# Attention with top-64 selection: index units by halves, first index data loaded one stage earlier, and a wider check

## The chip, the cores and the metric

One Trainium2 chip, one of its cores. The time is device microseconds of one execution of the whole program. Each number of the traces comes from one profiled execution.

## The reference

Input x is 4 batches of 2048 rows of 256. A feed-forward block, an attention block and the feed-forward block again are each added to x. What the change touches is the attention's choice of keys (4 index heads of 64, top 64):

```python
iq = (x @ w_iq.T + b_iq).reshape(B, S, IDX_HEADS, IDX_DIM)
ik = x @ w_ik.T + b_ik
iw = x @ w_iw.T + b_iw
head_scores = relu(einsum('bqhd,bkd->bhqk', iq, ik))
index_scores = einsum('bhqk,bqh->bqk', head_scores, iw)
_, top_idx = top_k(index_scores, 64)
mask = zeros((B, S, S), bool).at[..., top_idx].set(True)
logits = einsum('bqd,bkd->bqk', Q, K) * scale + where(mask, 0.0, -inf)
attn_out = einsum('bqk,bkd->bqd', softmax(logits), V)
```

## The kernel before

Three stages follow one another, with a barrier between them: `ffn_project_phase` (first feed-forward block and all projections, 16 groups of 512 rows, results stored to memory), `attention_phase` (64 tiles of 128 queries, 16 to a batch, against 2048 keys) and `ffn_phase`. All are written by hand: each engine runs its own list of instructions, and semaphores alone order them across engines.

A tile's index scores are made in eight units, one for each index head and half of the keys (`UNITS`, L1206). Unit n on TensorE (`score_unit`, L1436) is four matmuls of 512 keys into one of two PSUM halves, so it waits for relu n-2 (`relu_set`). ScalarE's `relu` (L1542) empties it, and `weight` (L1549) scales heads 2 and 1. POOL's `weigh` adds heads 3, 2, 1 and a tie term into `u` by halves (L1645 to L1658); VectorE's `scores` adds head 0 (L1689). VectorE then takes the eight largest of each of 64 groups of 32 keys (`group_best`, L1697, 64 instructions), the eight largest of all fourth to eighth ranks (L1703, copied at L1705), and in eight rounds the 64th largest of the first three ranks and these (`threshold_round`, L1714, L1716, L1712). ScalarE counts candidates against this threshold (`count_candidates`, L1571), writes `left`, which keys stay out (L1567), and turns the count, summed by TensorE (L1480), into a flag (`check_result`, L1576). VectorE reads the flag (`checked`, L1735); if it is set, it selects again by 16 passes over all 2048 scores.

A tile's softmax comes one tile later and its output two: `logits` on TensorE (four banks of 512 keys, two PSUM banks in turn), `mask` on VectorE (L1751, L1752), exponentials on ScalarE (L1560), then for each quarter transposes (TensorE L1447), `high` (ScalarE L1556), `low` (VectorE L1681) and `values` (TensorE). `tile` of each engine fixes in which order these steps of two or three tiles stand. SP issues the loads (`tile` in its block, L1303 to L1358) and waits ahead of each until its buffer is free, so a load stands behind those ahead of it in the list. `load_ik` brings a batch's index keys (1 MB), `load_iq` a tile's index queries (256 KB), `load_k` and `load_v` the keys and values (4.2 MB each a batch). All of these are in one buffer each; only qT has two.

## Time and profile before

| | us |
|---|---|
| median of 3 runs | 2674.55 (2671.84 to 2677.54) |
| the profiled execution | 2676.97 |
| its span, first to last instruction | 2675.1 |
| TensorE, VectorE, ScalarE, POOL busy | 2470.2, 2117.2, 1740.3, 1380.0 |
| mean granted clock of TensorE | 0.972 |

Busy time is the time in which an engine executed; TensorE's matmuls overlap, so its busy share is no share of its peak. In a timeline a row is one instruction or a run of equal ones, and what stands in brackets is the idle time of the engine before it and who ended it. The granted clock is 1.00 at 2.4 GHz and 0.50 at 1.2 GHz. Line numbers are those of the kernel before.

### The profile page before, as it was taken

Reading aid. Unit: us, or ns where it says so; the run is one execution under the profiler, and the core shown is the slowest. Engines: PE = TensorE matmul, PEld = TensorE weight load, DVE = VectorE, ACT = ScalarE, POOL = GpSimd, SP = SyncE. Lnnn points to the kernel's source line nnn. Section 1 sums busy time; section 2 is a strip of 40 time slices with the busy share of each in tenths; the row PEclk is TensorE's granted clock in tenths of the full one; section 3 lists DMA queues with packets and bytes.
Section 4 is the critical chain, followed back from the end, with each engine's and each line's share of the span. In section 5 each row is a group of like instructions: output and inputs, shape, how many; then the busy total and the mean of one; then the engine's idle time right before and its main releaser. Section 6 shows DMA issues by size and latency. Waiting matters only on the chain. (4 is left out here: it accounts for less than half of the span.)

```text
span 2675.1 us, 52310 instructions
## 1 busy us (share of the span) xinstructions
PE 2470.2 (92%) x14188; PEld 2046.9 (77%) x14188; DVE 2117.2 (79%) x8901; ACT 1740.3 (65%) x2193; POOL 1380.0 (52%) x1292
## 2 busy tenths in 40 slices
PE   4999999999649999999999999999999996999999
PEld 3788788887537887778888778887787874888888
DVE  4677877777438999889999899998999994666665
ACT  2445546455347888788888788887888882443433
POOL 0043232332467777777878687777877770000000
PEclk7999999999879999999999999999999998999999
DMA  3164655756751111251111421112411111112121
GB/s 96 56 177 129 177 152 151 188 135 172 197 175 45 47 47 47 52 172 47 47 47 47 152 83 47 47 47 70 159 49 48 47 40 34 56 63 65 60 63 48
DMA packets 231290, 239.60 MB, mean 90 GB/s; under 512 B 43856, under 2 KB 176976, under 8 KB 230736
## 3 DMA queue, kind: packets, MB, share of 16 engines
q1 hardware_dynamic: 231248, 239.10, 31.8%
q8 instruction: 19, 0.31, 0.0%
q14 instruction: 23, 0.19, 0.0%
HBM read 142.43 MB, written 96.60 MB: 89 GB/s over the span
## 5 line engine op out<-in xcount | busy, mean ns | idle before, releaser
L1542 ACT ACTIVATE relus<-zp 128x1024 f32<-128x1024 f32 x512 | 510.4, 1022 | 163.2 <-PE zp L1436 160.5
L1436 PE MATMUL zp<-ik,iq 128*128 128x512 f32 x2048 | 547.0, 405 | 73.3 <-DMA iq<-iq_scratch 68.1
L1436 PEld LDWEIGHTS zp<-ik,iq 128*128 128x128 f32 x2048 | 382.8, 192 | 160.0 <-issue 59.4
L1697 DVE MAX8 cand<-sc 128x8 f32<-128x32 f32 x4096 | 401.8, 191 | 0.0
L1650 POOL TENSOR_TENSOR u<-u,tie 128x512 f32<-128x512 f32 x256 | 327.3, 1300 | 10.7
L1658 POOL TENSOR_TENSOR u<-u,relus 128x512 f32<-128x512 f32 x256 | 328.7, 1307 | 1.1 <-ACT relus L1549 1.1
L1654 POOL TENSOR_TENSOR u<-u,relus 128x512 f32<-128x512 f32 x256 | 326.8, 1299 | 0.0
L1549 ACT ACTIVATE relus<-relus,iwp 128x1024 f32<-128x1024 f32 x256 | 295.2, 1153 | 21.4 <-DMA iwp<-iw_scratch 9.6
L1421 PE MATMUL op<-v,pTh 128*128 128x256 f32 x1024 | 304.3, 297 | 1.5 <-DVE pTl L1681 0.7
L1423 PE MATMUL op<-v,pTh 128*128 128x256 f32 x1024 | 286.1, 279 | 0.0
L1422 PE MATMUL op<-v,pTl 128*128 128x256 f32 x1024 | 285.9, 279 | 0.0
L1421 PE MATMUL lp<-kT,qT 128*128 128x512 f32 x512 | 220.5, 431 | 20.7 <-DVE mx L1752 17.3
L1689 DVE SCALAR_TENSOR_TENSOR sc<-relus,iwd,u 128x1024 f32<-128x1024 f32 x128 | 162.5, 1307 | 65.6 <-ACT relus L1542 46.1
L1752 DVE CUSTOM_DVE_ANT_0 pr<-lp,left 128x512 f32<-128x512 f32 x256 | 176.5, 690 | 47.0 <-issue 47.0
L1093 POOL TENSOR_TENSOR vec<-mvc,epsilon 128x4 f32<-128x4 f32 x16 | 4.5, 283 | 397.0 <-DVE mvc L1122 397.0
L1421 PEld LDWEIGHTS op<-v,pTh 128*128 128x128 f32 x1024 | 192.8, 188 | 17.2 <-DVE pTl L1681 12.6
L1556 ACT ACTIVATE pTh<-pt 128x512 fp32r<-128x512 f32 x256 | 152.0, 594 | 81.5 <-PE pt L1447 81.5
L1422 PE MATMUL lp<-kT,qT 128*128 128x512 f32 x512 | 203.5, 397 | 0.0
L1423 PE MATMUL lp<-kT,qT 128*128 128x512 f32 x512 | 202.7, 396 | 0.0
L1422 PEld LDWEIGHTS op<-v,pTl 128*128 128x128 f32 x1024 | 193.3, 189 | 2.7
L1423 PEld LDWEIGHTS op<-v,pTh 128*128 128x128 f32 x1024 | 192.7, 188 | 0.0
L1644 POOL TENSOR_TENSOR gate<-ones 128x1 f32<-128x1 f32 x128 | 26.1, 204 | 318.9 <-ACT relus L1542 283.2
(202 smaller groups left out, 6518.9 us busy)
## 6 DMA issues: line engine op xcount, KB each, us to landing
iq<-iq_scratch SPq DMA_DIRECT2D x128, 256.0 KB, 3.9
qT<-qT_scratch SPq DMA_DIRECT2D x64, 256.0 KB, 3.8
kT<-kT_scratch SPq DMA_DIRECT2D x64, 256.0 KB, 4.7
v<-v_scratch SPq DMA_DIRECT2D x32, 512.0 KB, 9.3
xaa<-in_x SPq DMA_DIRECT2D x16, 512.0 KB, 3.4
xra<-in_x SPq DMA_DIRECT2D x16, 512.0 KB, 6.2
csa<-in_cs_t SPq DMA_DIRECT2D x16, 512.0 KB, 6.2
x_scratch<-xoa SPq DMA_DIRECT2D x16, 512.0 KB, 5.4
```

Source lines behind the costliest of these rows:

```text
L1421: pe.matmul(to, lh, rh, start=start, stop=False)
L1422: pe.matmul(to, ll, rh, start=False, stop=False)
L1423: return pe.matmul(to, lh, rl, start=False, stop=stop)
L1436: ins = pe.matmul(zp[:, n % 2, k * KN:(k + 1) * KN], iq[:, part, head, :], ik[:, keys], start=(part == 0), stop=(part == 1))
L1542: act.activation(relus[:, head, keys], zp[:, n % 2, :], ACT.Relu).then_inc(relu_set, 1)
L1549: act.activation(relus[:, head, keys], relus[:, head, keys], ACT.Copy, scale=iwp[:, head:head + 1]).then_inc(weighted, 1)
L1650: pool.tensor_tensor(u[:, ks], u[:, ks], tie[:, k * KN:(k + 1) * KN], ALU.add).then_inc(pool_step, 1)
L1654: pool.tensor_tensor(u[:, ks], u[:, ks], relus[:, 2, ks], ALU.add).then_inc(pool_step, 1)
L1658: ins = pool.tensor_tensor(u[:, ks], u[:, ks], relus[:, 1, ks], ALU.add)
L1689: dve.scalar_tensor_tensor(sc[:, keys], relus[:, 0, keys], iwd[:, 0:1], u[:, keys], ALU.mult, ALU.add).then_inc(s_set, 1)
L1697: n = step(dve.max(ranks[:, g, :], quads[:, g // (BLOCK // GRP), g % (BLOCK // GRP), :, :]))
L1752: dve.tensor_tensor_reduce(out=pr[:, keys], in0=lp[:, n % 2, :], in1=left[:, keys], scale=SCALE, scalar=TAKEN, op0=ALU.subtract, op1=ALU.m ...
```

## The change

The units go by halves: all four heads of half 0, then those of half 1, and the lists of TensorE, ScalarE and VectorE are ordered anew around them. Index keys are loaded and waited for by halves; half 0 of the next batch when four units of the last tile are done. Keys, queries and both copies of the weights of the first tile have their buffers outside the stage and are loaded at the end of the first stage. The first tile's half 0 is weighed on VectorE, half 1 on POOL. POOL adds whole halves instead of two pieces. VectorE takes one more maximum, the eight largest of the eighth ranks, and the count sees them too. The diff, cut to its core:

```diff
+NSEEN = NCAND + 1 + 8
...
-SURPLUS = float(P * (NCAND + 1 - 8 - 7))
+SURPLUS = float(P * (NSEEN - 8 - 7))
...
+        w.iwd = sb(outer, nc, "iwd", [P, IH])
+        w.ik_loaded = [sem(outer, nc, f"att_ik{half}_loaded") for half in range(2)]
+        w.iq_loaded = sem(outer, nc, "att_iq_loaded")
+        w.iwp_loaded = sem(outer, nc, "att_iwp_loaded")
...
+            def load_first_index():
+                for half in range(2):
+                    for part in range(2):
+                        sp.dma_start(f32(w.ik[part * ID:(part + 1) * ID, half * HALF:(half + 1) * HALF]),
+                                     d.ik[part, :, half * HALF:(half + 1) * HALF]).then_inc(w.ik_loaded[half], 16)
+                    if half == 0:
+                        for a in range(2):
+                            sp.dma_start(f32(w.iq[a * ID:(a + 1) * ID, :, :, :]),
+                                         d.iq[0:1, :, :, :, :].rearrange("t part d h q -> (t d) part h q")
+                                         ).then_inc(w.iq_loaded, 16)
+                for t, loaded in ((w.iwp, w.iwp_loaded), (w.iwd, w.iwd_loaded)):
+                    sp.dma_start(t[:], d.iw[:, 0:1, :].rearrange("p t h -> p (t h)")).then_inc(loaded, 16)
...
+            load_first_index()
             store_projected(NG - 2)
             store_projected(NG - 1)
...
-    UNITS = [(3, 0), (2, 0), (1, 0), (3, 1), (2, 1), (1, 1), (0, 0), (0, 1)]
+    UNITS = [(head, half) for half in range(2) for head in (3, 2, 1, 0)]
...
-            def load_ik(b):
-                row = at(b * SEQ)
+            def load_ik(b, half):
+                row = at(b * SEQ + half * HALF)
                 if positive(b):
-                    sp.wait_ge(z_done, at(b * TB * NU))
+                    sp.wait_ge(z_done, at(b * TB * NU - NU + (half + 1) * (NU // 2)))
                 for part in range(2):
-                    sp.dma_start(f32(ik[part * ID:(part + 1) * ID, :]),
-                                 d.ik[part, :, bass.ds(row, SEQ)]).then_inc(ik_loaded, 16)
+                    sp.dma_start(f32(ik[part * ID:(part + 1) * ID, half * HALF:(half + 1) * HALF]),
+                                 d.ik[part, :, bass.ds(row, HALF)]).then_inc(ik_loaded[half], 16)
...
                     if j == TB - 2:
-                        load_ik(b + 1)
+                        load_ik(b + 1, 0)
                     load_iq(i + 2)
+                    if j == TB - 2:
+                        load_ik(b + 1, 1)
...
-            load_ik(0)
-            load_iq(0)
-            load_iwp(0)
-            load_iwd(0)
...
                 if n == 0:
                     pe.wait_ge(iq_loaded, (i + 1) * 32)
-                    pe.wait_ge(ik_loaded, (i // TB + 1) * 32)
+                if n % (NU // 2) == 0:
+                    pe.wait_ge(ik_loaded[half], (i // TB + 1) * 32)
                 if not isinstance(i, int) or i > 0 or n > 1:
...
                     score_unit(i + 1, 0)
                     score_unit(i + 1, 1)
-                if not first:
-                    logits(i - 1, 1 - parity, (2,))
-                if more > 1:
                     score_unit(i + 1, 2)
                 if not first:
-                    logits(i - 1, 1 - parity, (3,))
+                    logits(i - 1, 1 - parity, (2, 3))
+                if more > 1:
+                    score_unit(i + 1, 3)
                 if more > 0:
                     logits(i, parity, (0,))
                 if more > 1:
-                    score_unit(i + 1, 3)
                     score_unit(i + 1, 4)
                 if not first:
...
+                if more > 1:
+                    score_unit(i + 1, 6)
+                if not first:
                     transposes(i - 1, 2)
                 if more > 1:
-                    score_unit(i + 1, 6)
                     score_unit(i + 1, 7)
...
                 act.wait_ge(thr_set, i + 1)
-                act.activation(marks[:], cand[:, 0:NCAND + 1], ACT.Sign, bias=best[:, 7:8], scale=-1.0,
...
                 if more > 1:
                     relu(i + 1, 4)
-                    weight(i + 1, 2, 1)
+                    relu(i + 1, 5)
                 if not first:
                     high(i - 1, 1)
                 if more > 1:
-                    relu(i + 1, 5)
-                    weight(i + 1, 1, 1)
+                    weight(i + 1, 2, 1)
+                    relu(i + 1, 6)
                 if not first:
                     high(i - 1, 2)
                 if more > 1:
-                    relu(i + 1, 6)
-                    relu(i + 1, 7)
+                    weight(i + 1, 1, 1)
                 if not first:
                     high(i - 1, 3)
+                if more > 1:
+                    relu(i + 1, 7)
...
             pool.wait_ge(const_set, 3)
...
-            def weigh(i):
+            pool.tensor_scalar(tie[:], u[:, HALF:SEQ].bitcast(I32), TIE, 0.0, ALU.mult, ALU.add).then_inc(const_set, 3)
+            def weigh(i, halves=(0, 1)):
...
-                        pool.tensor_tensor(u[:, ks], u[:, ks], tie[:, k * KN:(k + 1) * KN], ALU.add).then_inc(pool_step, 1)
+                    pool.tensor_tensor(u[:, keys], u[:, keys], tie[:], ALU.add).then_inc(pool_step, 1)
                     pool.wait_ge(weighted, i * 4 + half * 2 + 1)
-                    for k, ks in enumerate(pieces):
-                        pool.wait_ge(pool_step, n + 2 + k)
-                        pool.tensor_tensor(u[:, ks], u[:, ks], relus[:, 2, ks], ALU.add).then_inc(pool_step, 1)
+                    pool.wait_ge(pool_step, n + 2)
+                    pool.tensor_tensor(u[:, keys], u[:, keys], relus[:, 2, keys], ALU.add).then_inc(pool_step, 1)
                     pool.wait_ge(weighted, i * 4 + half * 2 + 2)
-                    for k, ks in enumerate(pieces):
-                        pool.wait_ge(pool_step, n + 4 + k)
-                        ins = pool.tensor_tensor(u[:, ks], u[:, ks], relus[:, 1, ks], ALU.add)
-                    ins.then_inc(u_set, 1)
-                    n += 5
+                    pool.wait_ge(pool_step, n + 3)
+                    if len(halves) == 1:
+                        pool.wait_ge(u_set, 1)
+                    pool.tensor_tensor(u[:, keys], u[:, keys], relus[:, 1, keys], ALU.add).then_inc(u_set, 1)
+                    n += 3
                 pool.sem_clear(pool_step)
             pool.wait_ge(const_set, 6)
-            weigh(0)
+            weigh(0, halves=(1,))
             with pool.Fori(1, NT) as i:
...
                 dve.wait_ge(u_set, i * 2 + half + 1)
-                dve.wait_ge(relu_set, i * NU + 6 + half + 1)
+                dve.wait_ge(relu_set, i * NU + UNITS.index((0, half)) + 1)
...
                 dve.wait_ge(dve_step, n)
-                return step(dve.tensor_copy(cand[:, NCAND:NCAND + 1], cand[:, 7:8]))
+                dve.tensor_copy(cand[:, NCAND:NCAND + 1], cand[:, 7:8]).then_inc(dve_step, 1)
+                steps[0] += 1
+                return step(dve.max(cand[:, NCAND + 1:NSEEN], cand[:, NALL - NGRP:NALL]))
...
+            def weigh_first_half():
+                keys = slice(0, HALF)
+                dve.wait_ge(const_set, 6)
+                dve.wait_ge(iwp_loaded, 16)
+                dve.wait_ge(relu_set, UNITS.index((3, 0)) + 1)
+                dve.memset(dve_gate[:, 0:1], 0.0)
+                dve.scalar_tensor_tensor(u[:, keys], relus[:, 3, keys], iwp[:, 3:4], tie[:],
+                                         ALU.mult, ALU.add).then_inc(first_step, 1)
+                dve.wait_ge(first_step, 1)
+                dve.wait_ge(weighted, 1)
+                dve.tensor_tensor(u[:, keys], u[:, keys], relus[:, 2, keys], ALU.add).then_inc(first_step, 1)
+                dve.wait_ge(first_step, 2)
+                dve.wait_ge(weighted, 2)
+                dve.tensor_tensor(u[:, keys], u[:, keys], relus[:, 1, keys], ALU.add).then_inc(u_set, 1)
...
-                    checked(i - 1, other)
-                    mask(i - 1, (0,))
                     dve.wait_ge(cnt_set, i)
                 dve.wait_ge(s_set, 2 * i + 2)
                 dve.memset(dve_gate[:, NKN:NKN + 1], 0.0)
-                group_best(mine, range(0, 7))
+                group_best(mine, range(0, 12))
+                if before > 0:
+                    checked(i - 1, other)
+                    mask(i - 1, (0, 1))
+                group_best(mine, range(12, 26))
+                if before > 0:
+                    mask(i - 1, (2,))
                 if before > 1:
                     output(i - 2, inverse)
                 if before > 0:
-                    mask(i - 1, (1,))
-                group_best(mine, range(7, 23))
-                if before > 0:
-                    mask(i - 1, (2, 3))
+                    mask(i - 1, (3,))
                     negative_maximum(i - 1)
-                group_best(mine, range(23, 32))
-                group_best(mine, range(32, 52))
-                n = group_best(mine, range(52, 64))
+                group_best(mine, range(26, 32))
+                n = group_best(mine, range(32, 64))
                 n = best_of_later_ranks(n)
                 if before > 0:
                     low(i - 1, 0)
                 n = threshold_round(0, n)
                 n = threshold_round(1, n)
+                n = threshold_round(2, n)
                 if before > 0:
                     low(i - 1, 1)
-                n = threshold_round(2, n)
                 n = threshold_round(3, n)
...
+            weigh_first_half()
             tile(0, 0, before=0)
```

## Rows read from the trace of the kernel before

**Rows 1.** Busy time (PE, PEld, DVE, ACT, POOL) in attention, then clock, DMA, GB/s
```profile
736.00:2250.00 1514.00, 1410.24 (x7808) 1151.98 (x7808) 1323.84 (x7039) 1230.92 (x1408) 1137.11 (x1028) 0.98 0.24 70
```

**Rows 2.** L1571, the count: ns min/median/max, first and last start in us
```profile
L1571 ACT ACTIVATE marks<-cand,best x64: 465/467/468, 787.1 to 2225.6; 128x201 uint8<-128x201 f32 x64
```

**Rows 3.** Timeline of ScalarE, undisturbed tile: start us, us, operation, idle before
```profile
1815.82 0.60 ACT L1556 ACTIVATE pTh<-pt 128x512 fp32r<-128x512 f32 x1 [0.82 <-PE pt L1447]
1816.48 0.47 ACT L1571 ACTIVATE marks<-cand,best 128x201 uint8<-128x201 f32 x1
...
1819.04 0.25 ACT L1576 ACTIVATE redo<-pt,due 1x1 int32<-1x1 f32 x1
1820.24 1.95 ACT L1542 ACTIVATE relus<-zp 128x1024 f32<-128x1024 f32 x2 [0.95 <-PE zp L1436]
```

**Rows 4.** Timeline of VectorE, the tile before and the same tile
```profile
1794.98 2.58 DVE L1689 SCALAR_TENSOR_TENSOR sc<-relus,iwd,u 128x1024 f32<-128x1024 f32 x2
...
1803.07 0.69 DVE L1752 CUSTOM_DVE_ANT_0 pr<-lp,left 128x512 f32<-128x512 f32 x1 [0.23 <-issue]
...
1803.87 3.93 DVE L1697 MAX8 cand<-sc 128x8 f32<-128x32 f32 x41
1807.84 0.49 DVE L1703 MAX8 cand<-cand 128x8 f32<-128x320 f32 x1
...
1816.08 0.37 DVE L1712 MAX8 best<-cand 128x8 f32<-128x200 f32 x1
...
1817.32 2.48 DVE L1689 SCALAR_TENSOR_TENSOR sc<-relus,iwd,u 128x1024 f32<-128x1024 f32 x2
1820.47 0.06 DVE L1751 MEMSET dve_gate<- 1x1 f32 x1 [0.66 <-ACT redo L1576]
```

**Rows 5.** Timeline of TensorE, the same tile
```profile
1818.93 2.10 PE L1436 MATMUL zp<-ik,iq 128*128 128x512 f32 x8
1821.27 0.50 PE L1421 MATMUL lp<-kT,qT 128*128 128x512 f32 x1 [0.23 <-DVE mx L1752]
```

**Rows 6.** Timeline of POOL, the same tile and the one before
```profile
1792.73 2.55 POOL L1658 TENSOR_TENSOR u<-u,relus 128x512 f32<-128x512 f32 x2
...
1814.90 2.53 POOL L1658 TENSOR_TENSOR u<-u,relus 128x512 f32<-128x512 f32 x2
```

**Rows 7.** Timeline of ScalarE, counts on either side of the third batch change
```profile
1838.67 0.47 ACT L1571 ACTIVATE marks<-cand,best 128x201 uint8<-128x201 f32 x1
...
1868.16 0.47 ACT L1571 ACTIVATE marks<-cand,best 128x201 uint8<-128x201 f32 x1
```

**Rows 8.** Timeline of SP's DMA issues at the third batch change
```profile
1836.27 1.22 SPq L1303 DMA_DIRECT2D ik<-ik_scratch  x2
1837.75 1.35 SPq L1330 DMA_DIRECT2D iq<-iq_scratch  x2
```

**Rows 9.** Timeline of TensorE at the third batch change
```profile
1846.19 3.77 PE L1436 MATMUL zp<-ik,iq 128*128 128x512 f32 x8 [5.03 <-DMA iq<-iq_scratch]
```

**Rows 10.** Busy time in the stretch of that batch change
```profile
1843.64:1865.80 22.16, 19.38 (x83) 15.50 (x84) 14.27 (x93) 15.14 (x17) 15.69 (x15) 0.85 0.14 35
```

**Rows 11.** Timeline of SP's DMA issues at the start of the attention stage
```profile
736.29 1.17 SPq L1303 DMA_DIRECT2D ik<-ik_scratch  x2
...
759.29 1.25 SPq L1330 DMA_DIRECT2D iq<-iq_scratch  x2
```

**Rows 12.** Timeline of TensorE at the start of the stage
```profile
745.95 4.71 PE L1436 MATMUL zp<-ik,iq 128*128 128x512 f32 x12 [28.95 <-DMA iq<-iq_scratch]
...
772.07 5.27 PE L1436 MATMUL zp<-ik,iq 128*128 128x512 f32 x12 [12.81 <-DMA iq<-iq_scratch]
```

**Rows 13.** Timeline of POOL at the start of the stage
```profile
737.55 1.04 POOL L1632 TENSOR_SCALAR tie<-tie_i 128x1024 f32<-128x1024 int32 x1 [0.18 <-POOL tie_i L1630]
```

**Rows 14.** Timeline of VectorE at the start of the stage
```profile
767.84 1.28 DVE L1689 SCALAR_TENSOR_TENSOR sc<-relus,iwd,u 128x1024 f32<-128x1024 f32 x1 [6.03 <-POOL u L1658]
```

**Rows 15.** Waits of SP's queue, whole span (us in total, times, longest)
```profile
SPq L390 <- POOL iqla L691: 147.7, 16, 21.6
```

More of the change, by code:

```diff
@@ L1219, in attention_phase @@
         v = buf("v", [P, 2, TB, D], FP32R)
[L1220 to L1221 removed]
+        ik, iq = w.ik, w.iq
         qT = buf("qT", [P, 2, 2, DC, P], FP32R)
[L1223 to L1224 removed]
+        iwp, iwd = w.iwp, w.iwd
         x1t = buf("x1t", [P, D])
@@ L1286, in attention_phase @@
         pool_step = count("pool_step")
+        first_step = count("first_step")
         const_set = count("const_set")
@@ L1629, in _ @@
             pool.memset(due[:], SURPLUS).then_inc(const_set, 1)
-            pool.iota(tie_i[:], [[1, HALF]], base=0, channel_multiplier=0).then_inc(const_set, 1)
+            pool.iota(u[:, HALF:SEQ].bitcast(I32), [[1, HALF]], base=0, channel_multiplier=0).then_inc(const_set, 1)
             pool.wait_ge(const_set, 3)
-            pool.tensor_scalar(tie[:], tie_i[:], TIE, 0.0, ALU.mult, ALU.add).then_inc(const_set, 3)
-            def weigh(i):
+            pool.tensor_scalar(tie[:], u[:, HALF:SEQ].bitcast(I32), TIE, 0.0, ALU.mult, ALU.add).then_inc(const_set, 3)
+            def weigh(i, halves=(0, 1)):
                 pool.wait_ge(iwp_loaded, (i + 1) * 16)
                 n = 0
-                for half in range(2):
+                for half in halves:
                     keys = slice(half * HALF, (half + 1) * HALF)
```

23 lines of the change are left out of this document (9 added, 14 removed).

## Prediction

> **What bounds the kernel now.** I read the stretches first: the attention stage, about 736 to 2250 us of 2675, holds 57% of the span, and in it TensorE is busy 93% and VectorE 87% [rows 1]. Nothing outside it changes but eight loads, so only this stage can move. Next its rhythm. Each of the 64 query tiles has one count of candidates on ScalarE; the 64 starts run from 787.1 to 2225.6 [rows 2], 22.83 us apart on average. An undisturbed tile takes 22.17 us (the operations of one tile in rows 3 to 6 come back after that time). 63 such intervals would be 1396.7 us, 41.8 less than the 1438.5 that passed. In the timeline 11.1 of the 41.8 lie in the first two intervals, 21.7 in the three tiles in which the batch changes (one of them lasts 29.49 us [rows 7], the others 29.3 and 29.4), and 9.0 in the six tiles behind those, in which keys and values of the new batch are loaded.
>
> In an undisturbed tile no engine is full; a ring of waits sets 22.17 us. Count from the end of the last threshold round on VectorE, 1816.45 [rows 4]. ScalarE's count, left and redo end at +2.84 [rows 3]. VectorE has finished both score halves at +3.35, but its mask 0 starts at +4.02, 1.18 us after the redo flag [rows 4]; of these 1.18 us it idles 0.66. TensorE starts index unit 0 at +2.48, ScalarE its relu at +3.79 and TensorE the logits of bank 2 at +4.82, held by mask 0 [rows 3, 5]. Mask 3 waits for the logits of bank 3 and starts at +8.79 (1803.07 one period on; it idles 0.23 before it) [rows 4]. From there VectorE runs without a wait to the next threshold: 22.17 - 8.79 = 13.38 us.
>
> **Batch change.** The index keys of the next batch (1 MB) are issued when all eight units of the old tile are done, and the index queries behind them [rows 8]. TensorE idles 5.03 us [rows 9]; its next eight matmuls take 3.77 us where eight take 2.10 in the tile before [rows 5, 9], and the granted clock of the tile is 0.85 [rows 10], that is, part of it at 1.2 GHz after the idle time. New: half 0 of the keys is issued when four units are done, some 9 us before the last (+9.7 and +19.3 in the order below); the queries then follow the last unit as in any tile, and half 1 behind them has until unit 4. In an undisturbed tile the queries arrive in time without a visible wait [rows 5]. So the whole excess goes: 29.49 - 22.17 = 7.3, about 7.2 for each of three, 21.5 us. If the queries came late behind something else, the idle time would return in part: bound below 9, bound above 21.7. I take 21.5, since the ordinary tile is the nearest row. The two extra DMA issues ahead of the tile's qT and iwp loads cost SP 1.2 us (two of them take 1.17 [rows 8]) in three tiles; qT and iwp are needed later than that, so 0. The 9.0 us behind the batch changes stay: their loads are unchanged.
>
> **Start of the stage.** Now SP issues the first keys at 736.29 and TensorE starts at 745.95 [rows 11, 12]. With the loads in the stage before, TensorE waits only for the constant that POOL ends at 738.59 [rows 13]: 7.2 us earlier. VectorE's own weighing of half 0 (three operations of about 1.3 us, as the score operation [rows 14]) replaces 8.8 us of POOL work ahead of half 1, so the second score half, now at 767.84 after 6.03 us of waiting for POOL, comes some 9 us earlier. But tile 1 starts when its index queries arrive, 772.07 after 12.81 us of waiting [rows 12]; they are issued at 759.29 [rows 11] behind 8.4 MB of keys and values. The 1.3 MB now loaded earlier are 13% of the 10.2 MB that moved in these 35.8 us, 4.6 us; the most is the 7.2 us by which everything before shifts. I take 6.5, nearer the upper end since a fixed latency is saved too. The gain of VectorE's weighing is then hidden: the next thing late is the transfer of tile 1's queries. The moved loads cost SP about 4.7 us of issue (eight DMAs at nearly 0.6) ahead of the stores of the last two row groups. The first store of a group waits for POOL in any case, 147.7 us in 16 groups, 9.2 on average [rows 15], and the stage can end only with the last group's stores. Cost 0; the bound above is the 4.7 us, if a delayed store holds an engine.
>
> **The undisturbed tile.** Steps in the new order, same zero. Unit 2 now stands ahead of the logits of bank 2 and needs relu 0. Relu 0 can't start before +3.79 (TensorE's unit 0), so it ends at +4.81; unit 2 starts at +4.87, bank 2 at +5.80 (a unit of four takes 0.93), bank 3 at +7.18. Before, the order bank 2, unit 2, bank 3 from +4.82 brought bank 3 to the same +7.2. So mask 3 stays at about +8.76. Two conditions. ScalarE's relu 7 now stands between high 3 and the count; with high 3 at -0.6 relative to the threshold [rows 3] relu 7 ends at about +0.75 and redo at +3.6, just inside +3.79. And VectorE: scores to +3.35, a step of about 0.1 for its own result, twelve group maxima (0.093 each, from 41 in 3.93 us [rows 4]) to +4.6. The redo flag is there; the 1.18 us that follow the flag run partly beside the queued maxima as they now run beside the scores. Mask 0 at about +5.0, 14 maxima, masks 1 and 2 and the output reach mask 3 at +8.6. So TensorE's chain still ends last. Behind mask 3 there are 38 group maxima for 41 (-0.28) and one new maximum over 64 (between 0.09, a maximum over 32, and 0.49, one over 320 [rows 4]; by its width 0.13): 13.23 for 13.38. The second low part moves behind a third threshold round; transposes 2 then start some 0.7 us later, but high 2 is just ready when low 2 wants it, +0 to 0.15. Together 21.99 for 22.17: 0.18 less, over 58 tiles 10 us. Its bounds are a full 0.7 us of idle saved on VectorE with the chain on TensorE following (0.45 per tile, 26 us) and the losses among the rivals.
> POOL: half 1 starts after relu 4 at about +14.4, where POOL now comes free at about +14.2; three whole-half additions for six half ones are equal (2.53 for two [rows 6]). It ends at about +23.3, the scores of half 1 need it at +24.0. Cost 0. The eight more candidates in the count are 4% of a 0.47 us operation: 0. The wider check could start a new selection; one would cost about 37 us (sixteen passes over 2048 by widths, from 0.49 for 320 [rows 4]). I counted on the reference's inputs: of 8192 queries none has eight of its top 64 in one group of 32, the most is seven. So none starts.
>
> **Sum.** 21.5 + 6.5 + 10 = 38 us. The profiled execution took 2676.97 (span 2675.1 and 1.9 around it), so 2639; the median of the runs is 2674.55, 2.4 lower, so 2636.5, forecast 2637.
>
> **Rivals.**
> - POOL holds VectorE. In one tile in two the scores start 0.30 us before POOL's last pair ends, and the pair of score operations takes 2.58 instead of 2.48 [rows 4, 6]: 0.1 lost. In the new order POOL ends at +1.3 in the new tile, 0.5 after the scores could start. If they can't overlap at all, VectorE's own chain ends last, and the tile settles at 22.18: the 10 us are gone, 2647. Chance 0.13.
> The Trainium skill states this rule (SBUF — State Buffer, Who interferes with whom): a VectorE instruction with two SBUF inputs and a GpSimd instruction that reads SBUF contend, and the second fully blocks until the first ends. The 0.1 us for 0.30 of overlap speaks for less than that.
> - The flag's 1.18 us begin only when the twelve maxima are done. Mask 0 comes 0.7 later, mask 3 at +9.3, the tile takes 22.45 instead of 21.99: 28 - 16 = 12 us gained, 2662. Against it: today 0.5 of the 1.18 lie beside the scores [rows 4]. Chance 0.1.
> - The tile gets shorter than worked out, since a mask's wait shrinks with the ring: 2620 or less. Chance 0.13.
> - The batch change keeps its idle time in part, or the start is held by stores (the change doesn't do what it says): 2655. Chance 0.08.
> - Slower: ScalarE. Relu 7 and high 3 now precede the count. Redo, relu 0, unit 2 and both logits shift one for one once relu 7 ends later than +0.95; slack 0.2. Should high 3 fall behind by a further 1 us through the later low 1, the tile takes 22.85, +0.68 over 58 tiles = 39, against 28: 2686. It decides from a tile of 22.65 on. For it: ScalarE waits for transposes 3 already (0.82 [rows 3]). Chance 0.09.
> - The forecast, tile between 21.85 and 22.15, 2628 to 2646: 0.47.
>
> **Range and chances.** 2616 to 2668 leaves out the slower case and the far ends of the shorter one. About 0.2% is what a measurement can tell from no change. Faster 0.86, within 0.2% 0.05 (the far ends of the second and fourth rival), slower 0.09.
>
> **What would show it.** Batch changes: no TensorE wait for keys or queries, no clock at 1.2 GHz there, tile of 22 us; if a wait of a few us stays, the queries are late. Start: first index matmul near 738.7, tile 1's near 765.5. Undisturbed tile: the interval between counts (22.0; 22.18 is the POOL rival, 22.45 the flag, 22.8 ScalarE), the idle time before mask 0 and mask 3, and the end of relu 7 against the threshold. An interval above 22.65 makes the forecast wrong in sign; one below 21.8 makes it too careful.

## The result, and the profile after

The kernel with the change takes 2658.76 us (median of four runs, 2656.30 to 2662.23) against 2674.93 for the kernel before: a ratio of 0.9941, 95% interval 0.9923 to 0.9959, or 16.2 us less. The forecast was 2637, 37.5 us less. The profiled execution took 2662.23, the longest of the four, with a span of 2660.1 (15.0 less than before) and a mean granted clock of 0.976 (0.972 before).

The count of candidates on ScalarE, one for each tile, answers to [rows 2] (nanoseconds of one, first and last start):

```profile
L1589 ACT ACTIVATE marks<-cand,best x64: 461/473/477, 778.1 to 2209.5; 128x209 uint8<-128x209 f32 x64
```

The first count comes 9.0 us earlier and the last 16.1. If the intervals between them are sorted, the span's 15.0 us come apart as follows:

| part of the span | before | after | change | forecast |
|---|---|---|---|---|
| start of the span to the first count | 787.1 | 778.1 | -9.0 | -6.5 |
| first three intervals | 77.7 | 79.9 | +2.2 | -0.2 |
| three tiles in which the batch changes | 88.2 | 66.6 | -21.6 | -21.5 |
| two tiles behind each of those | 142.0 | 145.1 | +3.1 | -1 |
| the other 51 tiles | 1130.7 (22.17 each) | 1139.9 (22.35 each) | +9.2 | -9 |
| last count to the end | 449.5 | 450.6 | +1.1 | 0 |

Two of the three terms came as worked out, the start after the shift that is taken out below; the third, the undisturbed tile, has the wrong sign. Of the 9.2 us of the 51 tiles 1.0 is the very last interval (21.88 before, 22.86 after).

**The batch change.** SP's issues, TensorE and ScalarE's counts at the third batch change (the columns are those of [rows 7] to [rows 9]):

```profile
1814.40 1.20 SPq L1322 DMA_DIRECT2D ik<-ik_scratch  x2
...
1823.37 1.35 SPq L1349 DMA_DIRECT2D iq<-iq_scratch  x2
1824.90 1.17 SPq L1322 DMA_DIRECT2D ik<-ik_scratch  x2
```

```profile
1828.29 2.10 PE L1454 MATMUL zp<-ik,iq 128*128 128x512 f32 x8
```

```profile
1826.50 0.47 ACT L1589 ACTIVATE marks<-cand,best 128x209 uint8<-128x209 f32 x1
...
1848.65 0.48 ACT L1589 ACTIVATE marks<-cand,best 128x209 uint8<-128x209 f32 x1
```

Half 0 of the keys is issued 9 us ahead of the queries. The 5.03 us of waiting [rows 9] are gone, eight matmuls take 2.10 and not 3.77, and the tile takes 22.15 us instead of 29.49 [rows 7]. Busy time, clock and DMA in that tile and in the whole attention stage (columns as in [rows 1, 10]):

```profile
733.00:2233.00 1500.00, 1409.67 (x7808) 1143.63 (x7808) 1358.05 (x7108) 1196.53 (x1408) 1083.59 (x639) 0.98 0.24 69
1826.50:1848.65 22.15, 21.81 (x123) 17.63 (x123) 21.12 (x111) 18.68 (x23) 17.04 (x11) 1.00 0.28 70
```

In the stage TensorE is busy 94% and VectorE 91%, for 93% and 87%. The granted clock of the tile is 1.00, so 2.4 GHz throughout, where it was 0.85 behind the 5.03 us of idle time [rows 9, 10].

**The start.** TensorE's first index matmuls, those of tile 1, and POOL's constant (for [rows 12, 13]):

```profile
735.69 4.55 PE L1454 MATMUL zp<-ik,iq 128*128 128x512 f32 x12 [21.31 <-POOL tie L1651]
...
762.25 6.09 PE L1454 MATMUL zp<-ik,iq 128*128 128x512 f32 x16 [14.05 <-DMA iq<-iq_scratch]
```

```profile
734.60 1.04 POOL L1651 TENSOR_SCALAR tie<-u 128x1024 f32<-128x1024 int32 x1 [0.18 <-POOL u L1649]
```

POOL's constant starts 2.95 us earlier than before (737.55 [rows 13]): the first stage of the kernel ended that much sooner. Without this shift the first matmul would be at 738.6 (forecast 738.7) and tile 1's at 765.2 (forecast 765.5), and the first count comes 6.0 us earlier (forecast 6.5). The 3.0 us of the first stage belong to no step of the change; in the kernels below POOL's first operation of attention lies between 731.8 and 735.2, and in the kernel before at 736.3, with no order by whether the eight loads are in the first stage. So 3 of the 15 us that the profiled execution gained came by chance, as far as the runs tell.

**The undisturbed tile.** Timelines of one tile, ScalarE, VectorE, TensorE and POOL (for [rows 3] to [rows 6]):

```profile
1601.60 1.02 ACT L1560 ACTIVATE relus<-zp 128x1024 f32<-128x1024 f32 x1
...
1604.85 0.24 ACT L1594 ACTIVATE redo<-pt,due 1x1 int32<-1x1 f32 x1
1606.14 1.94 ACT L1560 ACTIVATE relus<-zp 128x1024 f32<-128x1024 f32 x2 [1.05 <-PE zp L1454]
```

```profile
1601.48 0.37 DVE L1730 MAX8 best<-cand 128x8 f32<-128x200 f32 x1
...
1602.43 2.83 DVE L1705 SCALAR_TENSOR_TENSOR sc<-relus,iwd,u 128x1024 f32<-128x1024 f32 x2
...
1606.86 0.06 DVE L1769 MEMSET dve_gate<- 1x1 f32 x1 [0.24 <-issue]
...
1611.22 0.69 DVE L1770 CUSTOM_DVE_ANT_0 pr<-lp,left 128x512 f32<-128x512 f32 x1 [0.29 <-issue]
...
1624.12 0.37 DVE L1730 MAX8 best<-cand 128x8 f32<-128x200 f32 x1
```

```profile
1604.84 2.11 PE L1454 MATMUL zp<-ik,iq 128*128 128x512 f32 x8 [0.54 <-DMA iq<-iq_scratch]
1607.22 1.19 PE L1454 MATMUL zp<-ik,iq 128*128 128x512 f32 x4 [0.28 <-ACT relus L1560]
1608.25 0.39 PE L1438 MATMUL lp<-kT,qT 128*128 128x512 f32 x1
```

```profile
1600.58 2.39 POOL L1675 TENSOR_TENSOR u<-u,relus 128x1024 f32<-128x1024 f32 x1
```

Zero is the end of the last threshold round, 1601.48 + 0.37 = 1601.85. Unit 0 starts at +2.99 because TensorE waits 0.54 us for the index queries. From there everything follows at fixed distances: relu 0 at +4.29, unit 2 at +5.37, bank 2 at +6.40, mask 3 at +9.37, and the next threshold ends 13.27 us after mask 3, at +22.64. Redo has ended at +3.24 and mask 0 starts at +5.01, so neither ScalarE nor the flag holds this chain. The medians of 33 such tiles (the third to the thirteenth of the first three batches) are 22.17 us before and 22.33 after; the shortest after is 22.10 and the longest 22.74. The length follows the start of unit 0: the five tiles with unit 0 at +2.40 to +2.49 take 22.09 to 22.19 us, the one with +3.11 takes 22.73.

Was this wait there before? Yes, in the tile next to the one from which I worked. TensorE and ScalarE of the kernel before, one tile ahead of [rows 5] and [rows 3], threshold end at 1794.30:

```profile
1797.10 2.12 PE L1436 MATMUL zp<-ik,iq 128*128 128x512 f32 x8 [0.24 <-DMA iq<-iq_scratch]
```

```profile
1798.41 1.94 ACT L1542 ACTIVATE relus<-zp 128x1024 f32<-128x1024 f32 x2 [1.27 <-PE zp L1436]
```

There unit 0 stands at +2.80 and relu 0 at +4.11, not at +2.48 and +3.79. Over 33 tiles of before the medians are +2.79 and +4.11, and the interval is 22.13 to 22.22 all the same, but for one of 22.37 (unit 0 at +3.21): bank 2 came ahead of unit 2 and waited for mask 0, which starts at +4.05 on VectorE's own chain, so queries as late as +3.0 cost nothing. In the new order unit 2 stands in front of bank 2, and unit 2 needs relu 0, which needs unit 0, which needs the queries.

### The profile page after: what moved, and what is told of

It is laid out like the page before. It is cut to its first block and busy times, and to the rows that moved or that the text cites. A ratio compares the mean times of both kernels' runs of the same rounds, so it can differ in the third digit from the quotient of the medians.

```text
span 2660.1 us, 51950 instructions
## 1 busy us (share of the span) xinstructions
PE 2465.5 (93%) x14188; PEld 2035.1 (77%) x14188; DVE 2150.3 (81%) x8969; ACT 1705.5 (64%) x2193; POOL 1326.1 (50%) x903
## 5 line engine op out<-in xcount | busy, mean ns | idle before, releaser
L1454 PE MATMUL zp<-ik,iq 128*128 128x512 f32 x2048 | 569.1, 405 | 70.5 <-DMA iq<-iq_scratch 27.3
L1454 PEld LDWEIGHTS zp<-ik,iq 128*128 128x128 f32 x2048 | 369.1, 190 | 173.2 <-ACT relus L1560 47.0
L1670 POOL TENSOR_TENSOR u<-u,relus 128x1024 f32<-128x1024 f32 x127 | 305.3, 2404 | 18.2
L1675 POOL TENSOR_TENSOR u<-u,relus 128x1024 f32<-128x1024 f32 x127 | 304.3, 2396 | 18.2
L1667 POOL TENSOR_TENSOR u<-u,tie 128x1024 f32<-128x1024 f32 x127 | 305.7, 2407 | 10.6
L1438 PE MATMUL lp<-kT,qT 128*128 128x512 f32 x512 | 211.4, 413 | 17.6 <-DVE mx L1770 16.7
L1440 PE MATMUL lp<-kT,qT 128*128 128x512 f32 x512 | 204.0, 398 | 0.0
L1439 PE MATMUL lp<-kT,qT 128*128 128x512 f32 x512 | 202.4, 395 | 0.0
L1705 DVE SCALAR_TENSOR_TENSOR sc<-relus,iwd,u 128x1024 f32<-128x1024 f32 x128 | 179.4, 1439 | 24.7 <-POOL u L1675 21.7
```

The source lines that it names most:

```text
L1438: pe.matmul(to, lh, rh, start=start, stop=False)
L1439: pe.matmul(to, ll, rh, start=False, stop=False)
L1440: return pe.matmul(to, lh, rl, start=False, stop=stop)
L1454: ins = pe.matmul(zp[:, n % 2, k * KN:(k + 1) * KN], iq[:, part, head, :], ik[:, keys], start=(part == 0), stop=(part == 1))
L1667: pool.tensor_tensor(u[:, keys], u[:, keys], tie[:], ALU.add).then_inc(pool_step, 1)
L1670: pool.tensor_tensor(u[:, keys], u[:, keys], relus[:, 2, keys], ALU.add).then_inc(pool_step, 1)
```

## Experiments

The theory, **Q**: the undisturbed tile is as long as the arrival of the index queries makes it. They have one buffer; their load waits for the last unit of the tile before, and unit 2 ahead of bank 2 passes the delay on to mask 3 one for one. Rivals: **P**, POOL's additions hold VectorE's first score operation, and with it mask 0; or the wider check costs more than 0.13 us; or the redo flag comes too late.

### Two query buffers in the kernel after

```diff
-        ik, iq = w.ik, w.iq
+        ik, iq = w.ik, [w.iq, buf("iq1", [P, 2, IH, P], FP32R)]
...
-                if positive(i):
-                    sp.wait_ge(z_done, at(i * NU))
+                if not isinstance(i, int) or i > 1:
+                    sp.wait_ge(z_done, at(i * NU - NU))
...
                 if more > 1:
+                    load_iq(i + 2, parity)
                     if j == TB - 2:
                         load_ik(b + 1, 0)
-                    load_iq(i + 2)
...
-                    pe.wait_ge(iq_loaded, (i + 1) * 32)
+                    pe.wait_ge(iq_loaded[q], (i // 2 + 1) * 32)
```

> The changed kernel with two buffers for the index queries in turn (4 KB more in each partition), so that a tile's queries are loaded one tile earlier. Theory Q (the queries come late): in the changed kernel unit 0 starts 0.27 us after the queries land, +2.70 from the threshold in the middle, and relu 0, unit 2, both logits and mask 3 follow it. With early queries unit 0 starts behind the check at +2.4, mask 3 at about +8.77 instead of +9.08, the undisturbed tile takes about 22.0 instead of 22.33, even from tile to tile: some 18 us less, about 2640. Theory P (POOL blocks VectorE's scores): the tile stays at 22.3 and the time at 2659.

Measured: 2638.93 us, ratio 0.987 (0.9854 to 0.9887), 19.8 less than the kernel after. The counts, then TensorE and VectorE's mask 0 in an undisturbed tile whose threshold ends at 1607.84:

```profile
L1589 ACT ACTIVATE marks<-cand,best x64: 461/473/478, 779.1 to 2185.0; 128x209 uint8<-128x209 f32 x64
```

```profile
1610.22 2.14 PE L1454 MATMUL zp<-ik,iq 128*128 128x512 f32 x8
1612.62 1.20 PE L1454 MATMUL zp<-ik,iq 128*128 128x512 f32 x4 [0.26 <-ACT relus L1560]
1613.68 0.50 PE L1438 MATMUL lp<-kT,qT 128*128 128x512 f32 x1
```

```profile
1612.93 0.69 DVE L1770 CUSTOM_DVE_ANT_0 pr<-lp,left 128x512 f32<-128x512 f32 x1
```

No wait for queries is left; unit 0 stands at +2.38, unit 2 at +4.78, bank 2 at +5.84, and the intervals are 22.09 to 22.22 but for the last two (22.25, 22.93). The 51 tiles take 22.16 us on average for 22.35, so they give 0.19 us each, 9.8 us. So Q stands for what was lost: without late queries the tile is even and as short as before. It doesn't give the tile that was forecast. I had expected 22.0 us and mask 3 at +8.77; the median tile takes 22.13 and has mask 3 at +8.89. Now two waits end together in front of bank 2: unit 2 (1612.62) is through its 1.03 us, as in the kernel after, at +5.81, and mask 0, which frees the bank, ends at 1613.62 (+5.78), 0.06 us ahead of bank 2. In 25 of 33 such tiles bank 2 starts 0.06 to 0.07 us behind mask 0's end; in the kernel after it is 2 of 33.

The other half of the gain lies elsewhere. The six tiles behind the batch changes fall from 145.1 to 132.8 us, and the second interval from 27.42 to 24.77. SP's issues behind the first batch change, in the kernel after and then with two buffers:

```profile
1144.87 1.39 SPq L1349 DMA_DIRECT2D iq<-iq_scratch  x2
1146.50 4.02 SPq L1332 DMA_DIRECT2D kT<-kT_scratch  x8
...
1151.47 0.33 SPq L1357 DMA_DIRECT2D iwp<-iw_scratch  x1
```

```profile
1131.54 1.39 SPq L1349 DMA_DIRECT2D iq<-iq_scratch  x2
1133.17 4.02 SPq L1332 DMA_DIRECT2D kT<-kT_scratch  x8
...
1144.24 0.33 SPq L1357 DMA_DIRECT2D iwp<-iw_scratch  x1
```

With one buffer SP stands before the query load until the last unit is through; two quarters of the new keys, 4.02 us of issues, and POOL's index weights are queued behind it. POOL and ScalarE then wait for those weights, as the waits from 790 to 2170 us of the kernel after show (us in total, times, longest):

```profile
POOL gate L1663 <- DMA iwp<-iw_scratch: 37.5, 6, 8.2
...
PE zp L1454 <- DMA iq<-iq_scratch: 12.2, 29, 0.7
...
ACT relus L1567 <- DMA iwp<-iw_scratch: 8.4, 3, 3.4
```

With two buffers all three rows are gone from that stretch.

### Two query buffers in the kernel before

The same edit, with the load ahead of the whole keys.

```diff
+                    load_iq(i + 2, parity)
                     if j == TB - 2:
                         load_ik(b + 1)
-                    load_iq(i + 2)
```

> The kernel before with two buffers for the index queries. Theory Q: there bank 2's logits wait for mask 0 whatever unit 0 does, so the undisturbed tile stays at 22.17; at the batch changes the queries (1845.93) no longer land after the keys (1843.66), about 2.3 us less in each of three; in all about 7 us less than the kernel before. If instead the queries set the tile in the kernel before too, the tile gets shorter by 0.2 or more, 12 us or more on top.

Measured: 2649.00, ratio 0.991 (0.9893 to 0.9926), 24 us less than before where I had expected 7. The undisturbed tile is 22.13 for 22.17, as expected: in the old order the queries are no bound. (The 51 tiles take 22.15 on average, in the kernel after with two buffers 22.16: once the queries are early, the new order makes the undisturbed tile no shorter than the old one.) Batch tiles take 26.0, 26.0 and 24.4 for 29.3 to 29.5. In the third TensorE now waits only for the keys:

```profile
1824.92 2.10 PE L1436 MATMUL zp<-ik,iq 128*128 128x512 f32 x8 [2.69 <-DMA ik<-ik_scratch]
```

And the tiles behind the batch changes, 142.0 us before, take 132.8, nine less; the second interval takes 23.94 for 26.94. My expectation had left SP's list out again, and that is the larger part of the difference. This simple edit alone brings 24 us, the change under study 16.

### TensorE's order back to bank 2, unit 2, bank 3

```diff
                     score_unit(i + 1, 1)
+                if not first:
+                    logits(i - 1, 1 - parity, (2,))
+                if more > 1:
                     score_unit(i + 1, 2)
                 if not first:
-                    logits(i - 1, 1 - parity, (2, 3))
+                    logits(i - 1, 1 - parity, (3,))
```

> The changed kernel with TensorE's old order of bank 2, unit 2, bank 3, nothing else undone. Theory: mask 0 now starts at +5.05 from the threshold, behind twelve group maxima, so bank 2 starts at +5.75, unit 2 at +7.15, bank 3 at +8.1 and mask 3 at +9.65 instead of +9.08: the tile takes 22.9 us instead of 22.33, the time 30 us more, 2690; the queries no longer matter. Rival: the order of TensorE is worth nothing, since unit 2 waits for relu 0 anyway: within 5 us of the changed kernel.

Measured: 2707.82, ratio 1.013 (1.0113 to 1.0147), intervals of 23.04 to 23.11 in the undisturbed tiles. TensorE and VectorE, threshold end at about 1604.4:

```profile
1607.00 2.09 PE L1454 MATMUL zp<-ik,iq 128*128 128x512 f32 x8 [0.16 <-issue]
1610.19 0.50 PE L1438 MATMUL lp<-kT,qT 128*128 128x512 f32 x1 [1.11 <-DVE mx L1773]
```

```profile
1614.20 0.69 DVE L1773 CUSTOM_DVE_ANT_0 pr<-lp,left 128x512 f32<-128x512 f32 x1 [1.10 <-issue]
```

With mask 0 moved behind twelve maxima, bank 2 waits 1.11 us for it, unit 2 stands behind bank 2, and mask 3 comes at +9.83. The tile is even: it no longer depends on the queries. The time is 49 us above the kernel after, where I had expected 30 (mask 3 at +9.65, 22.9 a tile). So the new order of VectorE needs the new order of TensorE, and the new order of TensorE is the one that lets the queries in. The reverse, the new order of TensorE with the old one of VectorE, was not run.

### POOL's additions in pieces again

```diff
-                    pool.tensor_tensor(u[:, keys], u[:, keys], tie[:], ALU.add).then_inc(pool_step, 1)
+                    for k, ks in enumerate(pieces):
+                        pool.tensor_tensor(u[:, ks], u[:, ks], tie[:, k * KN:(k + 1) * KN], ALU.add).then_inc(pool_step, 1)
...
+                    for k, ks in enumerate(pieces):
+                        pool.wait_ge(pool_step, n + 2 + k)
+                        pool.tensor_tensor(u[:, ks], u[:, ks], relus[:, 2, ks], ALU.add).then_inc(pool_step, 1)
...
+                    for k, ks in enumerate(pieces):
+                        pool.wait_ge(pool_step, n + 4 + k)
+                        ins = pool.tensor_tensor(u[:, ks], u[:, ks], relus[:, 1, ks], ALU.add)
```

> The changed kernel with POOL's additions in two pieces of 512 as before. Theory P: a whole-half operation holds the port that VectorE's score operation needs (its first one takes 1.45 to 1.64 us instead of 1.27); pieces give that back, mask 0 comes 0.2 to 0.3 earlier, the tile takes 22.1, 12 us less than the changed kernel. Theory Q: mask 3 waits for TensorE either way, the tile stays at 22.3, the time within 3 us of the changed kernel.

Measured: 2659.47, ratio 0.9946 (0.9929 to 0.9962), as the kernel after. But this run doesn't test P. The edit stands in a first definition of `attention_phase`; the same file defines `attention_phase` again further down, with whole-half additions, and the second definition is the one that ran. POOL's row in its trace shows it, 1024 columns in one operation:

```profile
1601.26 2.38 POOL L2672 TENSOR_TENSOR u<-u,relus 128x1024 f32<-128x1024 f32 x1
```

POOL has 903 instructions, as in the kernel after (1292 in the kernel before, which adds in pieces). So the run is a second measurement of the kernel after: 2659.47 beside 2658.76. What pieces would do was not measured.

What the other traces show of P. The score operations by line (busy time, mean ns of one), before and after:

```profile
L1689 DVE SCALAR_TENSOR_TENSOR sc<-relus,iwd,u 128x1024 f32<-128x1024 f32 x128 | 162.5, 1307 | 65.6 <-ACT relus L1542 46.1 <-POOL u L1658 15.9 <-issue 0.2
```

```profile
L1705 DVE SCALAR_TENSOR_TENSOR sc<-relus,iwd,u 128x1024 f32<-128x1024 f32 x128 | 179.4, 1439 | 24.7 <-POOL u L1675 21.7 <-issue 0.2
```

The mean is over both halves. The second half never runs beside an addition of POOL and takes 1.27 us. The first half is stretched, and in a regular way: in the 33 tiles of the kernel after it ends 1.08 us behind the end of POOL's last addition, whether it started 0.37 us (then it takes 1.45) or 0.57 us (then 1.64) ahead of that end. The same 1.08 us follow where the two run side by side far longer, as in this tile behind a batch change, POOL and then VectorE's pair:

```profile
1171.72 2.39 POOL L1675 TENSOR_TENSOR u<-u,relus 128x1024 f32<-128x1024 f32 x1
```

```profile
1172.13 4.26 DVE L1705 SCALAR_TENSOR_TENSOR sc<-relus,iwd,u 128x1024 f32<-128x1024 f32 x2
```

The pair takes 4.26 us, its first operation 3.06, and POOL ends at 1174.11. In the kernel before with two buffers, where POOL is through before the scores start in 61 tiles of 64, the first half takes 1.27 us. So VectorE's first score operation waits for POOL's addition, and from POOL's end to mask 0 it is 3.93 us in the kernel after, with one query buffer or two. In the kernel after, mask 0 stays at +5.06 while the tile varies with the queries, so P is not what makes its tile long. With two buffers bank 2 starts right behind mask 0, and there P may well be part of the bound; no run takes POOL's addition out of the way, so that stays open.

### Without the eighth ranks in the check

This kernel leaves out the maximum over the groups' eighth ranks, so that its check sees 201 values.

```diff
-NSEEN = NCAND + 1 + 8
+NSEEN = NCAND + 1
...
-                dve.tensor_copy(cand[:, NCAND:NCAND + 1], cand[:, 7:8]).then_inc(dve_step, 1)
-                steps[0] += 1
-                return step(dve.max(cand[:, NCAND + 1:NSEEN], cand[:, NALL - NGRP:NALL]))
+                return step(dve.tensor_copy(cand[:, NCAND:NCAND + 1], cand[:, 7:8]))
```

> The changed kernel without the maximum over the eighth ranks and with the count over 201 candidates as before (the widened check is undone). Both theories: VectorE from mask 3 to the next threshold needs 0.13 us less (13.12 instead of 13.25), the tile 22.2 instead of 22.33, about 8 us less than the changed kernel: 2651. If the maximum is hidden, nothing changes.

Measured: 2655.79, ratio 0.9935 (0.9918 to 0.9951), 3.0 us below the kernel after by the medians and 5.9 by the spans of the profiled executions (2654.2), with intervals of the ratios that overlap. Mask 3 to the next threshold takes some 0.08 us less over 33 tiles. In the kernel after the added maximum is this row:

```profile
1638.70 0.22 DVE L1723 MAX8 cand<-cand 128x8 f32<-128x64 f32 x1
```

It ends 0.14 us after the copy in front of it (1638.63 to 1638.78), which was there before. That is the 0.13 of the forecast, times 64 tiles 8 us. Less than 8 shows in the time. In this kernel POOL's last addition ends 0.09 us later after the threshold (+1.22 for +1.13), and mask 0 comes 0.10 later (+5.16 for +5.06): what is saved behind mask 3 is in part waited for in front of mask 0. The shortest tiles are as long as in the kernel after (22.11 and 22.10). So the wider check explains no more than the sum already had.

### The batch change undone, and the early loads undone

```diff
                 if positive(b):
-                    sp.wait_ge(z_done, at(b * TB * NU - NU + (half + 1) * (NU // 2)))
+                    sp.wait_ge(z_done, at(b * TB * NU))
...
                         load_ik(b + 1, 0)
-                    load_iq(i + 2)
-                    if j == TB - 2:
                         load_ik(b + 1, 1)
+                    load_iq(i + 2)
```

> The changed kernel with the next batch's index keys loaded whole when all eight units of the old tile are done, ahead of the queries, as before (the early half is undone). Theory: this part is worth what was forecast, 7 us at each of three batch changes: the tile there takes 29.4 us again instead of 22.2, TensorE idles 5 us in it and its clock falls to 1.2 GHz; 21 us more than the changed kernel, 2680. Rival: the order by halves and the rest carry part of it, under 12 us more.

Measured over ten runs: 2674.92, ratio 1.0003 (0.9994 to 1.0013), 16.2 us above the kernel after. The third batch tile on TensorE, and its stretch (28.39 us; busy times, then clock, DMA, GB/s):

```profile
1839.88 4.80 PE L1453 MATMUL zp<-ik,iq 128*128 128x512 f32 x12 [5.08 <-DMA iq<-iq_scratch]
```

```profile
1832.99:1861.38 28.39, 23.25 (x123) 19.12 (x123) 21.18 (x112) 18.79 (x23) 17.02 (x11) 0.88 0.31 73
```

The wait is back (5.08 for 5.03 [rows 9]) and the low clock with it (0.88). The batch tiles take 27.5, 28.8 and 28.4, 84.7 us together for 66.6 in the kernel after and 88.2 before. The 16.2 us lie between the 21 expected and the rival's 12. So with the whole load the rest of the change comes to nothing: what the start gains, the ordinary tiles and those behind the batch changes lose.

```diff
-            load_first_index()
...
+            load_ik(0, 0)
+            load_ik(0, 1)
+            load_iq(0)
+            load_iwp(0)
+            load_iwd(0)
             load_q(0, 0)
```

> The changed kernel with the first tile's index data loaded at the start of the attention stage, as before. Theory: TensorE starts 7 us later, tile 1's queries land 6.8 us later, the first count comes 6 to 7 us later after the stage's start: 6 us more than the changed kernel, 2665; the first stage takes as long as with the early loads. Rival: the moved loads also lengthen or shorten the first stage (its end came 3 us earlier in the profile of the changed kernel).

Measured: 2663.94, ratio 0.9965 (0.9951 to 0.998), 5.2 above the kernel after. From POOL's first operation of the stage to the first count it takes 52.4 us for 44.7. TensorE:

```profile
741.20 6.36 PE L1444 MATMUL zp<-ik,iq 128*128 128x512 f32 x16 [28.00 <-DMA iq<-iq_scratch]
```

The early loads are worth about what the forecast gave them (6.5). POOL's first operation of attention is at 731.8 here and at 733.3 in the kernel after; as that point moves by up to 3.4 us among the changed kernels, a cost of the loads in the first stage of a us or two can't be excluded, the 4.7 of the upper bound can.

### Tile 0's first half back on POOL

```diff
-            weigh(0, halves=(1,))
+            weigh(0)
...
-            weigh_first_half()
             tile(0, 0, before=0)
```

> The changed kernel with both halves of the first tile weighed on POOL (VectorE's part undone). Theory: tile 1 starts when its queries land behind keys and values, 762 us, whoever weighs tile 0, so the part is hidden: within 2 us of the changed kernel. Rival: it is on the path, 8 us more.

Measured: 2659.93, ratio 0.9936 (0.9919 to 0.9952). The second score half of tile 0, in this kernel and then in the kernel after:

```profile
759.42 1.29 DVE L1705 SCALAR_TENSOR_TENSOR sc<-relus,iwd,u 128x1024 f32<-128x1024 f32 x1 [8.32 <-POOL u L1675]
```

```profile
754.99 1.28 DVE L1705 SCALAR_TENSOR_TENSOR sc<-relus,iwd,u 128x1024 f32<-128x1024 f32 x1 [8.56 <-POOL u L1675]
```

Counted from TensorE's first index matmul (737.56 and 735.69) the scores come 2.6 us earlier when VectorE weighs (19.3 for 21.9), where the forecast had counted the whole 8.8 us of POOL's work as saved, and the time is the same, since tile 1's queries come last at the start. To see whether it pays once they don't, the same edit was made on the next kernel.

### The version that beats both

Two query buffers, and SP's list at the start in the order of need: tile 1's queries ahead of the keys, the values last.

```diff
             load_q(0, 0)
-            load_k(0, range(NKN))
-            load_v(0)
             load_iq(1, 1)
+            load_k(0, range(NKN))
             load_iwp(1)
             load_q(1, 1)
+            load_v(0)
```

> Two buffers for the index queries, and at the start tile 1's queries loaded ahead of the keys and its weights ahead of the values. Theory: undisturbed tiles as with two buffers alone (22.14); at the start tile 1's units follow tile 0's at once, POOL starts tile 1 at about 758 instead of 765.5, the first count comes some 8 us earlier: 2631, against 2639 with two buffers alone. Rival: POOL or the values' transfer takes the place of the queries, and nothing is gained over 2639.

Measured: 2626.46, ratio 0.982 (0.9804 to 0.9837), 48 us less than before and 32 less than the kernel after, and 5 below the 2631 expected. The counts run from 768.7 to 2172.4. TensorE at the start:

```profile
734.52 4.55 PE L1454 MATMUL zp<-ik,iq 128*128 128x512 f32 x12 [20.77 <-POOL tie L1651]
...
748.00 1.17 PE L1454 MATMUL zp<-ik,iq 128*128 128x512 f32 x4 [0.99 <-ACT relus L1560]
```

The 14 us without index matmuls ahead of tile 1 are gone: its units run from 748 on at ScalarE's pace. With tile 0's first half on POOL again:

```diff
-            weigh(0, halves=(1,))
+            weigh(0)
...
-            weigh_first_half()
             tile(0, 0, before=0)
```

> Two query buffers and tile 1's queries ahead of the keys (best1), with both halves of the first tile weighed on POOL. Theory: with the queries early POOL is what comes last at the start; it would finish tile 0 about 9 us later (it ends at 753.9 in best1) and start tile 1 so much later, less the 2 us that it waits for tile 1's weights there: 7 us more than best1, 2633. Rival: 0.

Measured: 2631.19, ratio 0.9831 (0.9815 to 0.9847), 4.7 above by the medians, though the intervals of the two ratios overlap and the first count comes only 2.6 us later from the start of the stage (39.1 for 36.5). The part that was worth nothing in the kernel after is worth some 3 to 5 us here, where 7 were expected.

## Why the prediction was right or wrong

- **Batch change, start of the stage**: right. The batch tiles gave 21.6 us (worked out 21.5), and undoing the keys by halves cost 16.2 by the medians; the start gave 6.0 (6.5), and 5.2 were lost without the early loads. VectorE's weighing is hidden behind tile 1's queries, as said, but by itself it brings the second score half 2.6 us earlier and not 9; the early loads do the rest. No redo ran, and POOL came free in time.
- **The undisturbed tile**: this is the step that failed. "Relu 0 can't start before +3.79 (TensorE's unit 0)" took unit 0 at +2.48 and relu 0 at +3.79 from the tile of rows 3 and 5, and "the queries arrive in time without a visible wait" from the same row. That tile was one of the few. In the median tile of before relu 0 stands at +4.11, and after the change at +4.01, so 0.22 us later than in the sum. A further 0.11 is the matmul block behind a wait: unit 2 to bank 2 takes 1.04 us and not the 0.93 of a block in a running stream. Together 0.33: 21.99 becomes 22.33, and -0.18 a tile becomes +0.16.
- **How much of it is the queries**: two buffers give back 0.19 us a tile. The other 0.15 to the forecast's 21.99 don't come back: relu 0 is then at +3.71, 0.08 better than in the sum, but unit 2 still takes 1.04 to bank 2, bank 2 to mask 3 takes 3.06 and not 2.96 since bank 2 now starts out of a wait for mask 0, and the rest is 0.02 longer. The median tile takes 22.13, and so does the kernel before with two buffers. So the shorter tile of the forecast did not exist in this form even with the queries in time.
- **Against the whole forecast**: 15.0 us of span came for the 38 worked out. In the table the 51 tiles are 18 us worse than forecast, the tiles behind the batch changes 4, the first three intervals 2, the end 1; the start is 2.5 better, by the 3 us of the first stage that were luck.
- **"In an undisturbed tile no engine is full"**: TensorE nearly was. Busy times (PE first) in a stretch of undisturbed tiles of the kernel before, by records in which the ends of matmuls are modelled:

```profile
1209.00:1319.00 110.00, 107.46 (x606) 88.09 (x604) 102.32 (x550) 95.41 (x111) 88.02 (x80) 1.00 0.18 47
```

  That is 98%, and a tile of 22.17 us with some 21.7 us of TensorE in it has 0.5 us to give. With two buffers in the kernel after the same stretch has 108.32 us. The gain of 0.18 us a tile, and the 0.45 of its upper bound even more, would have had to come out of that half us.
- What stood around that step was right: relu 7 ends as worked out (+0.77 in the tile above, +0.75 in the sum), redo ends at +3.24 inside +3.6, mask 0 starts at +5.06 (+5.0), and mask 3 to the next threshold takes 13.25 us (13.23).
- **"The 9.0 us behind the batch changes stay: their loads are unchanged"**: they grew by 3 us, and the reason was wrong. Those tiles were not held by their loads' transfers but by SP's list, in which the new keys and POOL's weights stand behind the wait of the query load. With two buffers the excess is gone, in either kernel.
- **Rivals.** POOL holding VectorE would have given a steady 22.18. VectorE's first score operation does wait for POOL, but the tile of the kernel after varies with the queries and averages 22.35. The steady 22.13 with two buffers is near this rival's tile, and whether POOL sets it is open. The flag's rival, 2662, hit the time by another way, as mask 0 is not late; ScalarE's is excluded by redo's end. None of them named the queries, though [rows 8, 9] show them as the last wait of a batch tile. TensorE's waits of before from 790 to 2170 us, a view that I had not weighed, have them in 32 tiles:

```profile
PE zp L1436 <- DMA iq<-iq_scratch: 26.4, 32, 5.0
```

- The range held the time, by its rivals' losses and not by the mechanism of the forecast.

The Trainium skill (SBUF — State Buffer, Who interferes with whom) says that a VectorE instruction with two SBUF inputs contends with a GpSimd instruction that reads SBUF, and that this contention is an exclusive lock. The trace agrees: the first score operation ends 1.08 us behind the end of POOL's addition whether the two ran side by side for 0.37 or for 1.98 us, where alone it takes 1.27. Some 0.2 us of it pass beside POOL, and all further overlap is lost. That is also the "0.1 us for 0.30 of overlap" in which the prediction read less than a full block: 0.30 less these 0.2.

## What to carry to other kernels

Before an operation is moved ahead of another, take the time of its operand's arrival over all tiles and not from one: a wait that hides behind a later one costs nothing until the order changes. A load from a single buffer makes the issuing queue wait for the last reader, and everything behind it in the list waits too; look at what stands there, for the second buffer may bring more through the queue than through its own transfer. Look in the trace of an experiment for the edit itself, as operation shapes and counts, before its time is read: a time that doesn't change may belong to an edit that never ran. When one of several edits is hidden, as the first half tile on VectorE was, measure it again once its cover is gone.

## What I had not expected of the hardware

- A single wait in SP's list cost more than the transfer behind it: the two buffers took 12.3 us from six tiles, 9.8 from 51.
- A matmul block of four that begins after a wait of 0.28 us takes 0.1 longer to its successor (1607.22 to 1608.25 in the kernel after) than one in a stream (0.93), although the granted clock is 1.00 in both. The time goes between the first matmul and the second, 0.34 us for 0.23.
- VectorE's first score operation, when POOL's last addition still runs at its start, ends 1.08 us behind that addition's end, for overlaps from 0.25 to 2.0 us and in every kernel here. Below 0.2 us of overlap nothing is lost. So in those tiles an earlier start of VectorE brought nothing.
